# Two thirds of a projection issued one gap later, in an attention and mixture-of-experts kernel

### What is the reference?

```python
Q = x @ W_Q.T; K = x @ W_K.T; V = x @ W_V.T            # 16 heads of 32
attn = einsum('bhqd,bhkd->bhqk', Q, K) / sqrt(32)       # causal: -inf above the diagonal
y = einsum('bhqk,bhkd->bhqd', softmax(attn), V)
x = layernorm(x + y @ W_O.T)
probs = softmax(x @ router_w.T + router_b)
out = (x @ expert_w[argmax(probs)].T + expert_b[argmax(probs)]) * max(probs)
x = layernorm(x + out)
```

### What does the change do?

`pieces(u, j)` says which pieces TensorE issues in group j. Only the branch of unit 0 is changed: the nine pieces 3 to 11 are spread over groups 0 to 7 by a rounding in the other direction. Groups 0 to 5 keep one piece each (3 to 8). Group 6 had pieces 9 and 10 and now has 9; group 7 had piece 11 and now has 10 and 11. So piece 10 moves from behind the scores of head 2 in group 6 to behind those of head 0 in group 7, and piece 11 from behind head 0 to behind head 2 of group 7. `tiles_made`, by which ScalarE and VectorE take a finished tile, gives the same groups as before (2, 5 and 7).

```diff
             if j >= 8:
                 return ()
-            return range((3 * j + 1) // 2, (3 * (j + 1) + 1) // 2) if u else range(3 + (9 * j + 1) // 8, 3 + (9 * j + 10) // 8)
+            return range((3 * j + 1) // 2, (3 * (j + 1) + 1) // 2) if u else range(3 + 9 * j // 8, 3 + 9 * (j + 1) // 8)
```

### What did one profiled run look like?

How to read it: one execution, slowest core, us unless ns; L and a number is a source line. 1 busy time by engine, 2 the same in 40 slices (tenths; PEclk the granted TensorE clock), 3 DMA queues, 4 the chain that set the end, 5 groups by cost and what they waited for, 6 DMA issues and landing times. The chain is left out here.

```text
span 2493.7 us, 41857 instructions
## 1 busy us (share of the span) xinstructions
PE 2304.9 (92%) x14080; PEld 1479.0 (59%) x14081; DVE 1459.7 (59%) x3931; ACT 1030.1 (41%) x2105; POOL 872.5 (35%) x1535
## 2 busy tenths in 40 slices
PE   1999999999999999999999999999999999529998
PEld 1754575557554765467546754575547554318886
DVE  2576366735664476537664677366735664356665
ACT  2245424552446234633454245424552445133333
POOL 2323324332423243333232332324332422236665
PEclk9999999999999999999999999999999999759999
DMA  8632244313531353225321643144313530164443
GB/s 296 168 82 85 68 127 137 111 60 100 164 102 65 89 173 83 94 70 177 81 93 50 164 113 95 65 121 142 114 57 96 154 94 6 55 208 149 150 144 121
DMA packets 130936, 282.07 MB, mean 113 GB/s; under 512 B 33027, under 2 KB 42243, under 8 KB 128453
## 3 DMA queue, kind: packets, MB, share of 16 engines
q1 hardware_dynamic: 100920, 208.62, 28.1%
q0 software_dynamic: 28304, 70.64, 9.5%
q10 hardware_dynamic: 1536, 0.53, 0.1%
HBM read 133.04 MB, written 47.53 MB: 72 GB/s over the span
## 5 line engine op out<-in xcount | busy, mean ns | idle before, releaser
L704 ACT ACTIVATE probs<-score 128x512 f32<-128x512 f32 (+3 forms) x1216 | 563.5, 493 | 539.0 <-PE score L1044 517.7
L579 POOL TENSOR_SCALAR_AFFINE_SELECT probs<-probs 128x256 f32<-128x256 f32 x512 | 215.1, 424 | 703.8 <-ACT probs L704 700.7
L794 DVE CUSTOM_DVE_ANT_0 maxp<-maxp,mask_qk 128x384 f32<-128x384 f32 (+3 forms) x696 | 323.4, 506 | 210.1 <-PE maxp L1032 208.5
L1044 PE MATMUL score<-q_stack,k_stack 97*128 97x512 f32 (+2 forms) x1216 | 425.2, 372 | 21.5 <-ACT probs L704 20.0
L975 PE MATMUL proj<-xt,w_qk 128*128 128x512 f32 x1284 | 362.4, 399 | 52.2 <-DMA w_qk<-w_qk_parts 51.2
L1064 PE MATMUL y_ps<-probs,v 128*32 128x512 f32 (+3 forms) x3072 | 327.3, 498 | 12.5 <-DVE rows L819 12.3
L1032 PE MATMUL maxp<-k_stack,q_stack 96*128 96x512 f32 (+2 forms) x1024 | 329.2, 365 | 8.8 <-DVE tile_max L789 4.4
L1064 PE MATMUL den_ps<-probs,ones_f 128*32 128x512 f32 (+3 forms) x3072 | 319.0, 486 | 0.0
L1044 PEld LDWEIGHTS score<-q_stack,k_stack 97*128 97x128 f32 x1216 | 224.5, 189 | 136.0 <-ACT probs L704 89.9
L975 PEld LDWEIGHTS proj<-xt,w_qk 128*128 128x128 f32 x1284 | 238.6, 191 | 107.5 <-DMA w_qk<-w_qk_parts 49.9
L1032 PEld LDWEIGHTS maxp<-k_stack,q_stack 96*128 96x128 f32 x1024 | 180.5, 188 | 134.1 <-DVE tile_max L794 44.7
(11 more groups left out here) (163 smaller groups left out, 2932.6 us busy)
## 6 DMA issues: line engine op xcount, KB each, us to landing
w_qk<-w_qk_parts SPq DMA_DIRECT2D x64, 512.0 KB, 3.8
q_stack<-w_vo_parts SPq DMA_DIRECT2D x16, 2048.0 KB, 8.5
q_stack<-parts SPq DMA_DIRECT2D x512, 64.0 KB
k_stack<-parts SPq DMA_DIRECT2D x512, 64.0 KB
got<-dispatched SPq DMA_DIRECT2D x75, 257.0 KB, 2.7
xt_raw<-x_t SPq DMA_DIRECT2D x32, 512.0 KB, 9.2
q_stack<-parts POOLq DMA_DIRECT2D x256, 64.0 KB, 2.3
k_stack<-parts POOLq DMA_DIRECT2D x256, 64.0 KB, 2.3
```

Source lines behind the costliest of these rows:

```text
L579: nc.gpsimd.affine_select(out=block, in_=block, compare_op=ALU.is_ge, fill=0.0, base=0, pattern=[[0, 2], [1, P]], channel_multiplier=-1)\
L704: nc.scalar.activation(probs[:, 4 * (n % PROBS) + h, c:BANK], score_bank(u, 4 * j + h)[:, c:BANK], ACT.Exp, scale=SCALE).then_inc(exp_done ...
L794: top = nc.vector.tensor_tensor_reduce(out=tile, in0=tile, in1=mask_qk[:, BANK - cols:BANK], scale=1.0, scalar=-3.0e38, op0=ALU.add, op1=A ...
L1044: nc.tensor.matmul(score_bank(u, i)[:, c0:BANK], k_st[u % SETS][0:3 * DH + 1, h, kb * P:(kb + 1) * P], q_st[u % SETS][0:3 * DH + 1, h, t * ...
```

### How fast was the old version?

| what | value |
|---|---|
| median of 3 runs | 2494.64 us (2492.52 to 2495.51) |
| profiled execution | 2495.51 us, span 2493.7 us |
| PE busy | 2304.9 us (92%) |
| DVE busy | 1459.7 us (59%) |
| ACT busy | 1030.1 us (41%) |
| POOL busy | 872.5 us (35%) |

### Did it help?

The kernel now needs 0.97% more time.

The changed kernel takes 2519.07 us (median of 4 runs, 2516.67 to 2519.80) where the kernel before took 2494.38 us beside it (4 runs, 2492.52 to 2495.51): +24.7 us, a ratio of 1.0097 with a 95% interval of 1.0079 to 1.0116. Eight more executions of the changed kernel took 2511.13 to 2527.14 us; the median of all twelve is again 2519.07. The profiled execution took 2532.87 us, more than any of the four timed ones, so a second trace of the same kernel was taken as well (2520.65 us); what the two share is counted for the change, and what only the first has is not.

The account below looks back on a forecast made before the run. The prediction took VectorE to set the pace from group 7 on, since a maximum tile waits until the tile three before it is reduced. 2494.6 + 8 x 1.7 (13.6) = 2508 us, range 2500 to 2514 us.

Parts of the forecast that it names:

- No work of TensorE's own is added: Groups 6 and 7, unit 0: group 6 shortens by what group 7 gains, some 0.94 us, so TensorE's own sum is zero.
- The delay through ScalarE and VectorE: Group 7, unit 0: ScalarE's copy near 406.2, VectorE's split near 406.8, the next reduce about 1.75 us late.
- Nothing regains it: After group 7, unit 0: TensorE comes out some 1.7 us late, with no piece left to regain it.
- The rival: Groups 8 and 9: VectorE's queue drains during two weighings, about 1.9 us each, giving 2493 us; chance within 0.2%: 0.08.
- 8 x 1.7 = 13.6 us: Unit 0, all 8 batches: TensorE's lateness of some 1.7 us each, 13.6 us in all, added to 2494.6.

### Why was the prediction right in its mechanism and too low in its sum?

**The main cause.** The last third of a K projection now comes out of TensorE some 3 us later within group 7 of unit 0. VectorE must split that projection before it may reduce further maximum tiles, because its instructions are in that order; it idles 3.62 us ahead of the split, for about 1.8 of them with a maximum tile ready behind it. TensorE runs out of PSUM banks for maximum tiles and waits 1.42 us in every batch. When the changed kernel kept TensorE's order and VectorE's split alone was put behind the maxima, it took 2504.88 us, where the changed kernel as it is took 2520.73 and the kernel before 2500.40 beside it. With nothing moved on TensorE and only ScalarE's rounding of that tile late, the kernel before took 2525.06.

**No work of TensorE's own is added.** The prediction had TensorE's own sum at zero. Right to about 0.1 us a batch (0.91 us more in group 7, 0.79 less in group 6). Group 6 lost 0.79 us, somewhat less than the 0.94 that was put for the middle third (its four matmuls take 0.91 by the next start), since the score matmul that opens group 7 now starts 0.38 us after the matmul before it, where it was 0.24: it waits for an exponential. With the last third alone moved, and the middle one left in group 6, the loss was the same 1.71 us a batch.

**The delay through ScalarE and VectorE.** Right to a few hundredths. The prediction had the split at 406.8 and the next reduce 1.75 us late. Group 6 of the second batch begins 4.64 us later in the changed kernel's trace than in that of before, and with these taken off the split came at 411.40 - 4.64 = 406.76, and the reduce at 412.00 - 4.64 = 407.36, 1.71 us after the 405.65 of before.

**Nothing regains it.** The prediction had TensorE some 1.7 us late at the maximum tile of 411.30, with nothing behind it to win that back. Right. That tile started at 417.62 - 4.64 = 412.98, 1.68 us late; the loss was there in full from the first maximum tile of group 8 on (408.10 instead of 406.40), and units 1 to 3 took as long as before. The rival, that VectorE's queue drains during the two weighings of groups 8 and 9 so that no time is lost, did not come true. VectorE does run dry in group 9, for 1.20 us in the changed kernel as for 1.21 before, but TensorE had waited by then, and through groups 8 and 9 it issued matmuls without a gap, so that it had no slack to make the wait up. From VectorE's timeline in the changed kernel:

```profile
420.63 0.70 DVE L794 CUSTOM_DVE_ANT_0 proj<-proj,mask_qk 128x512 f32<-128x512 f32 x1 [1.20 <-PE proj L1032]
```

**8 x 1.7 = 13.6 us.** Right as the direct part: 8 x 1.71 = 13.7. Wrong as the whole, and this is the step that failed. The sum took a wait of TensorE to cost its own length and had no term for the clock. In four of the eight batches the granted clock then fell to 0.50, that is 1.2 GHz, for 3.4 us, 0.8 to 1.8 us after TensorE had resumed, and the group behind took 5.8 to 6.0 us instead of 4.35: 6.3 us more in each of two traces of the changed kernel. 13.7 + 6.3 = 20.0, and when both kernels were timed again side by side the change measured 2520.73 - 2500.40 = 20.3 us. In the first comparison (2519.07 against 2494.38) it measured 24.7 us (19.7 to 28.9 by the interval), and the 4.7 us that are left of it there are not explained. The kernel before was itself 6.0 us slower in the second comparison than in the first, and the intervals of both ratios overlap. So 2494.4 + 20.0 = 2514.4 of the measured 2519.07 us are accounted for, which is already at the upper end of the range; the drops of the clock are 6.3 of the 11 us by which the forecast of 2508 was too low, and the rest stays open.

The trace of before held the warning. It had two such drops outside unit 0, at 1121.3 and at 2135.1 us, and each came within half a microsecond of the end of a long wait. From its timeline of PE:

```profile
1120.87 1.53 PE L1105 MATMUL maxp<-probs,rw 128*32 128x512 f32 x8 [2.07 <-ACT probs L723]
1122.33 2.98 PE L988 MATMUL proj<-q_stack,xt 128*128 128x512 f32 x7
...
2130.63 1.75 PE L1087 MATMUL proj<-q_stack,parts 128*128 128x512 f32 x7
2134.72 4.57 PE L1087 MATMUL proj<-q_stack,parts 128*128 128x512 f32 x12 [2.34 <-POOL parts L586]
```

Seven matmuls of the same kind took 1.75 us at the full clock, so twelve would have taken about 3 us instead of 4.57: an estimate of 1.6 us for a drop. How often one comes could not be read there. With one in half the batches the sum would have been 2494.6 + 13.6 + 6.4 = 2515 us, and a range as wide as the one given would have held the time. As it was, the upper end, 2514 us, left 6 us above the forecast for everything that the sum had not counted.

**How sure is the second part?** That the lower clock costs 1.5 to 1.7 us where it lasts 3.4 us is read directly from the rows. That the wait brings it on rests on counts over the traces of five kernels. At the end of group 7 of unit 0 there was no drop in 16 batches whose wait was 0.41 us or none (the kernel before; the split behind the maxima), 10 in 24 batches at 1.42 us (the change, twice; the last third alone moved), 6 in 8 at 1.91 us (the rounding alone late). All 25 short drops in the six traces stand at the end of a wait of over 1.1 us. Which batches are hit differs from one execution to the next, and what decides that stays open. The Trainium skill, in "TensorE: Matmul & The Clock Gate", section "Part 1: The HAM clock gate (the "warmup" mystery)", gives the gate two states, the full and the half rate, and says that it goes by how busy the engine has lately been; these traces agree in so far as 1.00 and 0.50 are their only levels.

### What carries over to other kernels?

A tile here passes from TensorE through ScalarE to VectorE, and each engine takes its instructions in program order. When the matmul that completes such a tile moves later, it delays not only the tile but everything that stands behind the tile's instruction on VectorE. So compare the idle time ahead of that instruction with how much later its data will come; the rest is what the work behind it loses. When a change gives a saturated TensorE a new wait of a microsecond or two, price the wait at its length plus the chance of a short half-clock stretch behind it (here 1.6 us in 10 of 24 cases), and look for such stretches behind the waits that the kernel already has. If a producer must move, move its consumer behind the independent work as well: that took back about three quarters of the loss here (15.8 of 20.3 us).

### What did the runs show of the hardware?

A wait of TensorE of 1.42 us, after which it worked without a gap again, was followed within 2 us by 3.4 us at half the granted clock in 10 of 24 cases; each cost 1.5 to 1.7 us, as much again as the wait itself. A wait of 0.41 us was never followed by one in 8 cases. No such stretch stood without a wait of 1.13 us or more beside it, in 25 of them. The kernel before spread over 3.0 us in 4 runs of the first comparison and over 12.3 us in 13 runs of the second, and the changed kernel over 16.0 us in twelve, so that differences of a few microseconds between the two comparisons mean nothing by themselves.
